# Layer-norm squares from the sum, a later centring, and the masked layer ahead of the flag's branch

**Profiler page.** How to read it: one execution, slowest core, us unless ns; L and a number is a source line. 1 busy time by engine, 2 the same in 40 slices (tenths; PEclk the granted TensorE clock), 3 DMA queues, 4 the chain that set the end, 5 groups by cost and what they waited for, 6 DMA issues and landing times. The chain is left out here.

```text
span 644.4 us, 8560 instructions
## 1 busy us (share of the span) xinstructions
PE 591.5 (92%) x2482; PEld 267.4 (41%) x2482; DVE 549.6 (85%) x657; ACT 550.8 (85%) x724; POOL 373.4 (58%) x712
## 2 busy tenths in 40 slices
PE   8799779899999999999999999999999999896473
PEld 6434324344444444444444444444444444342121
DVE  4796997999888998898899988899889889988772
ACT  0797558999999999999999999999999999978832
POOL 0126286665655666666666565566666666655562
PEclk9999679999999999999999999999999999989888
DMA  8981234546555453556563655535355554453342
GB/s 320 322 255 50 49 82 83 113 84 132 98 92 114 84 114 81 123 99 131 99 132 82 130 99 101 107 81 113 81 125 99 100 98 98 82 99 82 64 74 76
DMA packets 184579, 71.65 MB, mean 111 GB/s; under 512 B 168144, under 2 KB 176336, under 8 KB 183888
## 3 DMA queue, kind: packets, MB, share of 16 engines
q1 hardware_dynamic: 184528, 71.07, 50.3%
HBM read 20.72 MB, written 8.39 MB: 45 GB/s over the span
## 5 line engine op out<-in xcount | busy, mean ns | idle before, releaser
L539 ACT ACTIVATE junk<-z_sb,t_col 128x2048 f16<-128x2048 f32 x128 | 254.9, 1992 | 9.1 <-POOL t_col L436 8.1
L954 PE MATMUL z_ps<-t_syn,xhT 128*128 128x512 f16 x1024 | 231.0, 379 | 2.7 <-DVE t_syn L660 2.7
L954 PEld LDWEIGHTS z_ps<-t_syn,xhT 128*128 128x128 f16 x1024 | 99.8, 98 | 134.5 <-issue 18.3
L967 PE MATMUL o_ps<-t_out,hT 128*128 128x512 f16 x512 | 123.9, 399 | 17.9 <-DMA hT<-hh 14.3
L417 POOL TENSOR_SCALAR tmp<-signs,dev 128x1 f32<-128x1 f32 x64 | 45.4, 710 | 152.1 <-ACT junk L539 152.1
L937 PE MATMUL u_ps<-weff,xT_sb 128*128 128x512 f32 x256 | 118.6, 607 | 3.2 <-ACT x1s L558 2.4
L974 PE MATMUL o_ps<-t_out,hT 128*128 128x512 f16 x512 | 119.0, 387 | 0.0
L832 DVE SCALAR_TENSOR_TENSOR z_sb<-z_sb,thr 128x2048 f32<-128x2048 f32 (+1 forms) x33 | 75.4, 2287 | 28.2 <-DVE flag L810 26.7
L576 ACT ACTIVATE hh<-z_sb,sc 128x2048 f16<-128x2048 f32 (+1 forms) x33 | 64.3, 1951 | 30.1 <-DVE z_sb L832 30.1
L967 PEld LDWEIGHTS o_ps<-t_out,hT 128*128 128x128 f16 x512 | 51.8, 102 | 85.4 <-issue 26.6
L761 DVE SCALAR_TENSOR_TENSOR hh<-z_sb,sc,hh 128x2048 f16<-128x2048 f32 (+1 forms) x33 | 75.4, 2287 | 13.5 <-ACT hh L576 13.5
(11 more groups left out here) (118 smaller groups left out, 586.2 us busy)
## 6 DMA issues: line engine op xcount, KB each, us to landing
xT_sb<-in_xT SPq DMA_DIRECT2D x16, 512.0 KB, 4.7
out_y<-y_sb SPq DMA_DIRECT2D x32, 256.0 KB, 2.8
z_sb<-in_w_synT SPq DMA_DIRECT2D x4, 1024.0 KB, 13.7
hh<-in_w_outT SPq DMA_DIRECT2D x2, 1024.0 KB, 9.8
z_sb<-in_w_outT SPq DMA_DIRECT2D x2, 1024.0 KB, 10.4
hT<-hh SPq DMA_TRANSPOSE x66, 4.4
weff<-in_wT SPq DMA_DIRECT2D x2, 512.0 KB, 4.9
w_sb<-in_dwT SPq DMA_DIRECT2D x2, 512.0 KB, 6.3
```

What stands on the lines that cost most here:

```text
L539: a_.activation(junk[:, n % 2, :], z_sb[:, t % ZS, :], ACT.Sign, bias=at, scale=-1.0, accum_out=signs[:, j, r:r + 1]).then_inc(counted, 1)
L954: last = mm(z_ps[:, c, b * BANK:(b + 1) * BANK], xhT[:, j, h * KD + k, :], t_syn[:, k, n0:n0 + BANK], start=k == 0 and h == 0, stop=k == K ...
L967: mm(o_ps[t % OS][:, :], hT[:, j, 0, c, :], t_out[:, c, :], start=c == 0, stop=False)
```

**Starting point.**

| what | value |
|---|---|
| time, median of 3 runs | 645.19 us (644.47 to 648.13) |
| profiled execution, its own time | 646.16 us |
| its span | 644.4 us |
| granted TensorE clock, mean | 0.966 of full speed |
| TensorE matmul busy (PE) | 591.5 us, 92% |
| ScalarE busy (ACT) | 550.8 us, 85% |
| VectorE busy (DVE) | 549.6 us, 85% |
| GpSimd busy (POOL) | 373.4 us, 58% |

**Reference program.**

```python
def _layernorm(x, eps=1e-05):
    m = jnp.mean(x, axis=-1, keepdims=True); v = jnp.var(x, axis=-1, keepdims=True)
    return (x - m) / jnp.sqrt(v + eps)

y   = einsum('bsi,oi->bso', x, W + delta_W)
x1  = _layernorm(x + y)
z   = x1 @ ternary_quant(W_syn).T + b_syn             # 4096 x 2048
thresh = top_k(z, 204)[0][:, -1:]
hidden = where(z >= thresh, relu(z), 0.0)
out = hidden @ ternary_quant(W_out).T + b_out
r   = x1 + out
v   = (r - mean(r)) * rsqrt(var(r) + 1e-5) * gamma + beta
result = _layernorm(x1 + v)
```

**Change tried.** The masked layer is written to `w_sb`, not in place, and `hidden` is issued ahead of `general`; the transposes wait for a new semaphore, `h_checked`, which VectorE raises behind the branch. If the branch is taken, the mask and its cast are made again inside it. The squares of the second and third layer norms take the sum as bias with a scale of -512, not the mean from GpSimd, and the variance is scaled accordingly. `centre` runs behind the second square and no longer waits for the scale `rs`; `add_v` does.

```diff
 def transpose_hi(t):
+    sp.wait_ge(h_checked, t + 1)
...
 def square2(s, t):
-    act.wait_ge(r_mean, t + 1)
+    act.wait_ge(r_made, t + 1)
...
-    a_.activation(junk_ln[:, 1, :], o_ps[t % OS][:, :], ACT.Square, bias=nmean[:, 0, t % 2:t % 2 + 1],
+    a_.activation(junk_ln[:, 1, :], o_ps[t % OS][:, :], ACT.Square, bias=sums[:, 0, t % 2:t % 2 + 1], scale=-float(D),
...
 def square3(s, t):
-    act.wait_ge(v_mean, t + 1)
+    act.wait_ge(v_made, t + 1)
...
 def hi_h(t):
-        a_.activation(hh[:, t % 2, 0, cut], z_sb[:, t % ZS, cut], ACT.Copy, scale=sc[:, 6:7]).then_inc(h_hi, 1)
+        a_.activation(hh[:, t % 2, 0, cut], w_sb[:, cut], ACT.Copy, scale=sc[:, 6:7]).then_inc(h_hi, 1)
...
 def hidden(t):
-        v.scalar_tensor_tensor(z, z, thr[:, t % 2:t % 2 + 1], z, ALU.is_ge, ALU.mult).then_inc(h_made, 1)
+        v.scalar_tensor_tensor(w_sb[:, cut], z, thr[:, t % 2:t % 2 + 1], z, ALU.is_ge, ALU.mult).then_inc(h_made, 1)
...
 def general(t):
     with dve.If(good != P):
...
+        v.scalar_tensor_tensor(w_sb[:, :], z, thr[:, j:j + 1], z, ALU.is_ge, ALU.mult)
+        dve.drain()
+        v.tensor_scalar(hh[:, j, 0, :], w_sb[:, :], sc[:, 6:7], None, ALU.mult)
+        dve.drain()
+    dve.sem_inc(h_checked, 1)
...
-def centre(s, t):
-    dve.wait_ge(rs_ready, ln_no(s - 1))
+def centre(t):
+    dve.wait_ge(r_mean, t + 1)
+    dve.wait_ge(sq_done[1], t + 1)
...
 def add_v(s, t):
     dve.wait_ge(centred, t + 1)
+    dve.wait_ge(rs_ready, ln_no(s - 1))
...
 (stage loop)
     if live(d):
-        centre(s, d)
+        centre(d)
     if live(f):
+        hidden(f)
         general(f)
-        hidden(f)
     if live(d):
         add_v(s, d)
```

More of the change, by code:

```diff
@@ L30 @@
 VAR_EPS = LN_EPS * X_SCALE * X_SCALE
+SS_SCALE = 1.0 / D ** 3
 ROUNDS = 5
@@ L206, in postln_kernel @@
         h_made = sem("h_made")
+        h_checked = sem("h_checked")
         h_hi = sem("h_hi")
@@ L360, in mean_r @@
                 pool.wait_ge(r_made, t + 1)
-                wait(pool, sq_done[1], t - 1)
+                wait(pool, centred, t - 1)
                 g.tensor_scalar(nmean[:, 0, t % 2:t % 2 + 1], sums[:, 0, t % 2:t % 2 + 1], -1.0 / D, None, ALU.mult)\
@@ L366, in mean_v @@
                 pool.wait_ge(v_made, t + 1)
-                wait(pool, sq_done[2], t - 1)
+                wait(pool, b3_ready, t - 1)
                 g.tensor_scalar(nmean[:, 1, t % 2:t % 2 + 1], sums[:, 1, t % 2:t % 2 + 1], -1.0 / D, None, ALU.mult)\
@@ L375, in scales @@
                 wait(pool, sq_done[2], upto(e))
-                g.tensor_scalar(var[:, j, :], ss[:, j, :], 1.0 / D, VAR_EPS, ALU.mult, ALU.add).then_inc(ln_var, 1)
+                g.tensor_scalar(var[:, j, :], ss[:, j, :], SS_SCALE, VAR_EPS, ALU.mult, ALU.add).then_inc(ln_var, 1)
                 pool.wait_ge(ln_var, ln_no(s))
@@ L501, in square1 @@
                 wait(act, sq_done[0], t)
-                a_.activation(junk_ln[:, 0, :], u_ps[:, :], ACT.Square, scale=1.0 / X_SCALE,
+                a_.activation(junk_ln[:, 0, :], u_ps[:, :], ACT.Square, scale=D / X_SCALE,
                               accum_out=ss[:, s % 2, 0:1]).then_inc(sq_done[0], 1)
             def square2(s, t):
-                act.wait_ge(r_mean, t + 1)
+                act.wait_ge(r_made, t + 1)
                 wait(act, ln_var, ln_no(s - 2))
                 wait(act, sq_done[1], t)
-                a_.activation(junk_ln[:, 1, :], o_ps[t % OS][:, :], ACT.Square, bias=nmean[:, 0, t % 2:t % 2 + 1],
+                a_.activation(junk_ln[:, 1, :], o_ps[t % OS][:, :], ACT.Square, bias=sums[:, 0, t % 2:t % 2 + 1], scale=-float(D),
                               accum_out=ss[:, s % 2, 1:2]).then_inc(sq_done[1], 1)
             def square3(s, t):
-                act.wait_ge(v_mean, t + 1)
+                act.wait_ge(v_made, t + 1)
                 wait(act, ln_var, ln_no(s - 2))
                 wait(act, sq_done[2], t)
-                a_.activation(junk_ln[:, 2, :], o_ps[t % OS][:, :], ACT.Square, bias=nmean[:, 1, t % 2:t % 2 + 1],
+                a_.activation(junk_ln[:, 2, :], o_ps[t % OS][:, :], ACT.Square, bias=sums[:, 1, t % 2:t % 2 + 1], scale=-float(D),
                               accum_out=ss[:, s % 2, 2:3]).then_inc(sq_done[2], 1)
@@ L760, in lo_h @@
                     dve.wait_ge(h_hi, t + 1 + i)
-                    v.scalar_tensor_tensor(hh[:, j, 1, cut], z_sb[:, t % ZS, cut], sc[:, 6:7], hh[:, j, 0, cut], ALU.mult,
+                    v.scalar_tensor_tensor(hh[:, j, 1, cut], w_sb[:, cut], sc[:, 6:7], hh[:, j, 0, cut], ALU.mult,
                                            ALU.subtract).then_inc(h_lo, 1)
@@ L766, in below @@
                 wait(dve, max8_done, t)
+                wait(dve, h_lo, t)
                 z = z_sb[:, t % ZS, :]
@@ L793, in evac @@
                 if c == 0:
-                    wait(dve, h_lo, t - ZS + 1)
+                    wait(dve, h_made, t - ZS + 1)
                 if t == KD:
@@ L804, in lo_x, with hidden @@
                 v.tensor_tensor(xh[:, j, 1, :], x1s[:, t % XS, :], xh[:, j, 0, :], ALU.subtract).then_inc(x_lo, 1)
+            def hidden(t):
+                dve.wait_ge(thr_made, 2 * t + 2)
+                for cut in parts(t):
+                    z = z_sb[:, t % ZS, cut]
+                    v.scalar_tensor_tensor(w_sb[:, cut], z, thr[:, t % 2:t % 2 + 1], z, ALU.is_ge, ALU.mult).then_inc(h_made, 1)
             def general(t):
                 j = t % 2
+                z = z_sb[:, t % ZS, :]
                 dve.wait_ge(flag_ready, t + 1)
@@ L813, in general @@
                 with dve.If(good != P):
-                    v.tensor_copy(w_sb[:, :], z_sb[:, t % ZS, :])
+                    dve.wait_ge(h_hi, t + len(parts(t)))
+                    dve.drain()
+                    v.tensor_copy(w_sb[:, :], z)
                     dve.drain()
@@ L843, in add_v @@
                 dve.wait_ge(centred, t + 1)
+                dve.wait_ge(rs_ready, ln_no(s - 1))
                 dve.wait_ge(x1g_made, t + 1)
                 wait(dve, v_mean, t - 1)
+                wait(dve, sq_done[2], t - 1)
                 v.scalar_tensor_tensor(o_ps[t % OS][:, :], o_ps[t % OS][:, :], rs[:, (s - 1) % 2, 1:2], x1g[:, t % 2, :],
@@ L852, in add_r @@
                 wait(dve, r_mean, t - 1)
+                wait(dve, sq_done[1], t - 1)
                 v.scalar_tensor_tensor(o_ps[t % OS][:, :], o_ps[t % OS][:, :], sc[:, 11:12], x1b[:, t % 2, :],
@@ L890, in _ @@
             evac(2, 0)
+            hidden(0)
             general(0)
-            hidden(0)
             scale_vecs()
```

**After the run.** The edit saved 1.3% of the run time.

The changed kernel takes 637.38 us (median of 4 runs, 636.37 to 639.08), the kernel before 646.26 us beside it (644.47 to 648.13). The ratio is 0.9869, with a 95% interval of 0.9839 to 0.9900. A second measurement, on another occasion, gave 637.93 against 645.69 us, ratio 0.9870 (0.9849 to 0.9891). The forecast was 640.2 us in a range of 636.5 to 644.5: right in direction and range; the gain was forecast as 5.0 us and measured as 7.8 and 8.9 us.

What follows compares the result with a forecast made beforehand. TensorE was taken to pace tile 3 to about 28, the mask-to-selection ring both ends. Gains of 1.4 us (start), 2.8 us (end) and 1.0 us (last layer norm), less 0.2 us, made 5.0 us: 640.2 us, range 636.5 to 644.5.

Steps and rivals of the forecast that it cites:

- The middle gains nothing: Tile 3 to about tile 28: TensorE sets the pace at 17.47 us per tile, so time taken from other engines buys nothing.
- the ring of mask, cast, count, threshold update and selection: Chain said to pace the stage where TensorE waits, at tile 3 and the last tiles; shortened by 0.94 us per turn.
- the shorter ring lets VectorE run ahead: Reason given for not expecting TensorE to stall on the later flag read, whose margin was put at 0.8 us.
- The start, forecast 1.4 us: At tile 3 TensorE waits 2.90 us for VectorE's `ok`; one to two turns come off, about 1.4 us.
- The last tiles, forecast 2.8 us: For the last tiles the flags wait again, 1.36 and 0.91 us; three shorter turns were to save 2.8 us.
- 0.94 us: Gain per turn: the masked layer starts behind `centre`, at 320.25, not at 321.19 after the 0.86 us of the branch.
- The closing layer norm, forecast 1.0 us: Last layer norm: loses `centre` (0.77 us) behind the scale and the mean (0.23 us) ahead of the last square, 1.0 us.
- 0.2 us back at the last tile: The last tile's first transpose now waits for the flag behind both mask halves, costing about 0.2 us.
- The danger named, that TensorE waits for the later read of the flag: If VectorE runs 1.1 us later against TensorE, each of 26 stages stalls 0.3 us: 648 us; not expected.

**Why the prediction was right in kind and too small.**

**The main cause.** The change took 7.8 to 8.9 us. Some 6 us of that come because VectorE's mask no longer waits for the flag's branch, in the stretches where TensorE waits for VectorE: the start, and the last four tiles. The masked layer moved ahead of the branch without any change to the layer norms gave 639.62 against 645.69 us; the layer norms alone gave 644.02 us. The branch left out of the kernel before gave 638.93 against 645.76 us, the same gain by another way. The traces show the place: from the flag of tile 0 to that of tile 3 it took 58.73 us before, 56.67 us with the mask alone moved and 58.73 us with the layer norms alone; the last four turns took 69.97, 66.38 and 67.95 us.

**The middle gains nothing: right.** The forecast said that TensorE paces the stages from tile 3 to about 28. From the flag of tile 3 to that of tile 27 it is 419.33 us in both traces, 17.47 us per stage. Two experiments show it from either side. With GpSimd's `x1 + beta` moved ahead of its scales, so that it no longer ran beside VectorE's `ok`, VectorE ran ahead until it waited 0.9 us per stage for TensorE, and the stage stayed at 17.47 us. With 1.73 us of TensorE's work per tile left out, the stage of the kernel before fell to 17.44 us only, the pace of the ring of mask, cast, count, threshold update and selection. That the shorter ring lets VectorE run ahead, as the forecast said, is right too.

**The start, forecast 1.4 us: a little small.** From the flag of tile 0 to that of tile 3 it took 2.05 us less; tile 3's wait of 2.90 us became 1.24 us, and 0.38 us came earlier. Another 0.86 us of the two traces' difference lies ahead of the flag of tile 0, where fillers at the program's start took 8.48 us in place of 9.27, and is not the change's.

**The last tiles, forecast 2.8 us: the term that was mis-sized.** It was counted as three turns of the ring of 0.94 us each. In the two traces it was 5.52 us in four turns: 1.27, 2.60, 1.01 and 0.64 us. A second trace of the changed kernel has 4.81 us. Three things were not in the forecast's count.
- The first turn starts with a lead. At tile 27 VectorE's `ok` was ready 0.55 us ahead of TensorE's flag before (546.55 against 547.10 us) and 1.63 us ahead after (542.56 against 544.19). TensorE hid the ring's shorter turn in the middle, and the lead that it built up was paid out when TensorE's stage became short.
- In the trace before, the second turn met a lower clock. Behind a wait of 2.87 us the next pass took 6.55 us, not 3.63, with a granted clock of 0.62 as the mean of 562 to 571 us, between the levels of 1.2 and 2.4 GHz; VectorE then waited 1.57 us for `z`. After the change the wait is 1.60 us and the pass takes 3.63 us.
- 0.94 us per turn fits the last two turns (1.01 and 0.64 us), but not the middle. With TensorE relieved, a turn in the middle took 17.44 us before and 17.36 us after as a mean, 17.28 us in most turns, so only 0.08 to 0.16 us were won there. Had the ring paced the middle too, the forecast's 0.94 us would have been far too much.

**Why the ring won so little in the middle.** The 0.94 us were read as if the ring were one chain. VectorE's own stream of instructions is a second one, and it was nearly full: in the kernel before with TensorE relieved it was idle for 1.7 us of a 17.44 us turn. The branch stayed on that stream. Its idle time grew from 0.87 to 1.2 us per turn in the two runs with TensorE relieved, which took back most of the 0.35 us that VectorE had waited for ScalarE's cast. And the squares without the mean hardly helped the ring, because of `ok`, a 128x1 operation, which takes 0.22 us at its shortest: it ended with GpSimd's 128x512 addition in either kernel. With the squares alone changed `ok` began 0.16 us earlier in the stage, ended at the same place and took 1.11 us, not 0.94. The swap of GpSimd's order shows what that costs: with the addition ahead of the scales `ok` took 0.22 us, the turn from tile 3 to tile 4 took 16.60 us, not 17.19, and the changed kernel fell by about 4 us to 633.72 us. The Trainium skill, on the page "GPSIMD Engine Reference", section "Specifications", says that GpSimd's interfaces to SBUF are shared with VectorE, with contention when VectorE's instruction has two SBUF inputs; the trace agrees in so far as `ok` has two such inputs and was held for as long as the addition ran. GpSimd's small power (0.89 us), which ran beside `ok` after the swap, did not hold it.

**The closing layer norm, forecast 1.0 us: right.** From the last tile's `r` to the end of the last ScalarE operation it took 8.42 us before and 7.12 us after (633.44 to 641.86, 625.11 to 632.23 us), 1.30 us less: `centre` (0.76 us) runs beside the making of the scale, and the means of r and v are off the chain.

**0.2 us back at the last tile: not there.** The forecast had the last tile's first transpose wait for the flag. From the last flag to that transpose it took 4.24 us before and 4.11 us after.

**The danger named, that TensorE waits for the later read of the flag: did not occur.** In a stage of the middle the read ended at 318.71 us, and the pass that needs it began at 320.64 us; in the whole trace such passes waited for it once, 0.2 us.

**Open.** How much of the end's gain is the lower clock in the kernel before cannot be told from medians. That kernel's runs spread from 642.2 to 648.1 us, those with the mask ahead of the branch and nothing else changed from 639.4 to 640.5 us; and after like waits the next pass was not always slow (2.89 us, then 3.63 us, with the squares alone changed; 3.08 us, then 5.01 us, with all of the layer norms). Nor is it shown why the idle time from the flag's read to VectorE's next operation is longer with the mask ahead of the branch (median 1.16 us) than before (0.86 us). With the branch left out it was 0.34 and 0.04 us, so the branch itself made 0.82 us in both, and the other 0.30 us come with the order.

**What to carry to other kernels.**

Before you price a shorter chain, ask which engine paces each stretch: a chain that lies 0.03 us per stage under the pacing engine gains nothing there when it gets shorter, but the lead that it builds up is paid out where that engine's work thins, in the last tiles. Count a never-taken branch as its engine's time even when the critical work has been moved ahead of it, and ask of a tiny operation that takes many times its least time (1.1 us, not 0.22) what on another engine it ends with. Move such a neighbour together with the waits behind it: GpSimd's addition put ahead of the scales made the changed kernel about 4 us faster and the kernel before 5.7 us slower (650.87 against 645.17 us). In the kernel before, `centre` then waited 0.53 us for the later scale and the idle time at the branch grew from 0.86 to 1.14 us; in the changed one `centre` doesn't wait for the scale.

**What the runs showed of the hardware that was not expected.**

- Less work made the kernel slower: with 1.73 us per tile of matmuls left out, a pass in the set-up took 5.73 us, not 3.68 us, and the whole 647.93 us against 645.76 us. The granted clock from 30 to 55 us was 0.80 as a mean there, between the levels of 1.2 and 2.4 GHz, and 1.00 before. Ahead of that, from 26 to 32 us, TensorE ran shorter passes with longer waits between them: 0.6 us behind waits of 0.7 to 0.8 us and then one of 1.66 us, where in the full kernel it was 1.0 us behind waits of 0.3 to 0.8 us and then one of 1.23 us. The Trainium skill, on the page "TensorE: Matmul & The Clock Gate", section "What's actually happening", has a clock of two levels, 1.2 and 2.4 GHz, set by how busy the engine has been; the trace agrees in so far as the clock fell behind the longer waits.
- Filler matmuls paid: 16 of them in a wait of about 4 us brought the 16 matmuls behind it from 5.24 to 3.61 us and the kernel from 637.38 or 637.93 us, by the occasion, to 635.58 us.
- A branch that is never taken left VectorE idle from the read of a flag to the next operation for 0.86 us in the median with the mask behind it and 1.16 us (mostly 1.05 to 1.53 us) with the mask ahead; without the branch it was 0.04 and 0.34 us. The branch itself was worth 0.82 us in both orders.
- A 128x1 operation on VectorE took 0.22 us beside a 128x3 power on GpSimd and 1.11 us beside a 128x512 addition there.
